# Fetching 14 groups of rows one row at a time on SyncE's and ScalarE's queues instead of by GpSimd's gathers

## The diff under test

In stages e1 and e2b groups 35, 70, 105, 140 and 175, in stages e3a and e3b groups 70 and 140, are left out of GpSimd's gather loop. Their rows go to one further buffer (`extra`, in the place of `xts`), and are fetched one row at a time by direct transfers: for each of 128 lanes an engine loads four row numbers from a small array in DRAM (`extra_index`, stored there beforehand by SyncE) to registers, and issues four transfers of one row each. In e1 and e2b SyncE takes lanes 0 to 63 and ScalarE lanes 64 to 127; in e3a and e3b SyncE takes all. The buffer is free for the next fetch once the group before it that used it is summed; the first fetch of a stage waits for the stage's group 0. In e2b ScalarE's fetch stands behind its self copies in program order.

```diff
+        EVERY = {"e1": 35, "e2b": 35, "e3a": 70, "e3b": 70}
+        EXTRA = {s: [EVERY[s] * (j + 1) for j in range((NG - 1) // EVERY[s])] for s in EVERY}
+        extra_index = {s: dram(f"extra_index_{s}", [P, len(EXTRA[s]) * G]).bitcast(i32) for s in ("e1", "e2b", "e3a")}
+        extra_index["e3b"] = extra_index["e3a"]
...
+        extra = xts[:, :, :].rearrange("p a b -> p (a b)")[:, 0:G * 264].rearrange("p (g w) -> p g w", g=G)
...
         def gathered(s, n, h):
 
-            return 16 * G * (NG // R) * turn[s] + (16 * G // R) * (n - h) + 16 * G
+            earlier = sum(len([m for m in range(h, NG, R) if not is_extra(x, m)]) for x in STAGES[:turn[s]])
+            return 16 * G * (earlier + len([m for m in range(h, n + 1, R) if not is_extra(s, m)]))
+
+        def after_rows(eng, s, n, h):
+
+            if is_extra(s, n):
+                each = 16 * P * G // len(FETCHERS[s]) * (EXTRA[s].index(n) + 1)
+                for who in FETCHERS[s]:
+                    after(eng, f"extra_{s}_{who}", each)
+            else:
+                after(eng, of(s, f"rows_ready{h}"), gathered(s, n, h))
+
+        def rows_of(s, n, h):
+            return extra if is_extra(s, n) else rows4[:, h, :, :]
+
+        FETCHERS = {"e1": ("sp", "act"), "e2b": ("sp", "act"), "e3a": ("sp",), "e3b": ("sp",)}
+
+        def store_extra_index(sp, s, slots, words, word):
+
+            with nc.allow_non_contiguous_dma(reason="one word an edge of a few tiles, once"):
+                for j, n in enumerate(EXTRA[s]):
+                    sp.dma_start(extra_index[s][:, j * G:(j + 1) * G],
+                                 slots[:, n * G * words:(n + 1) * G * words].rearrange("p (g w) -> p g w", w=words)[:, :, word])\
+                        .then_inc(sem(f"index_stored_{s}"), 16)
+
+        def fetch_extra(eng, kind, who, s, table, width):
+
+            share = P // len(FETCHERS[s])
+            first_lane = FETCHERS[s].index(who) * share
+            after(eng, f"index_stored_{'e3a' if s == 'e3b' else s}", 16 * len(EXTRA[s]))
+            with eng.Fori(0, len(EXTRA[s])) as j:
+                for p in range(first_lane, first_lane + share):
+                    _, at = nc.values_load_multi_w_load_instructions(
+                        extra_index[s][p:p + 1, bass.ds(j * G, G)], engines=(kind,), min_val=0, max_val=table.shape[0] - 1,
+                        skip_runtime_bounds_check_because="a row's number, as the gathers take it")
+                    if p == first_lane:
+                        after(eng, "group_sum", j * (SUMS[s] * EVERY[s]) + (sums0[s] + SUMS[s]))
+                    for k in range(G):
+                        eng.dma_start(extra[p:p + 1, k, 0:width], table[bass.ds(at[k], 1), :])\
+                            .then_inc(sem(f"extra_{s}_{who}"), 16)
 
         def gather_loop(pool, s, table, width, slots, words, word, free):
 
             for n in range(NG):
                 h = n % R
+                if is_extra(s, n):
+                    continue
                 free(n, h)
...
@@ sum_pe
-                after(pe, f"rows_ready{h}", gathered(s, n, h))
-                sum_group(pe, s, n, h, width, lambda k: rows[:, h * G + k, 0:width])
+                after_rows(pe, s, n, h)
+                sum_group(pe, s, n, h, width, lambda k: rows_of(s, n, h)[:, k, 0:width])
...
@@ sync
                 w_load(0, 0)
                 w_load(1, 1)
+                store_extra_index(sp, "e1", sd_i, KD, 0)
+                for h in range(2):
+                    sp.wait_ge(sem(f"top_stored{h}"), TOP_STORED[h])
+                fetch_extra(sp, mybir.EngineType.SP, "sp", "e1", table1, C)
...
+                sp.wait_ge(sem("gs_decoded"), 3)
+                store_extra_index(sp, "e2b", ss_i, KS, 1)
+                store_extra_index(sp, "e3a", ss_i, KS, 0)
...
+                fetch_extra(sp, mybir.EngineType.SP, "sp", "e2b", table2b, C)
...
                 table_rows("t2", table3[0])
+                sp.wait_ge(sem("table_stored"), TABLE_STORED["t2"])
+                fetch_extra(sp, mybir.EngineType.SP, "sp", "e3a", table3[0], 2 * D)
                 table_rows("t3", table3[1])
+                sp.wait_ge(sem("table_stored"), TABLE_STORED["t3"])
+                fetch_extra(sp, mybir.EngineType.SP, "sp", "e3b", table3[1], 2 * D)
...
@@ scalar
                 top_rows_act(act)
+                act.wait_ge(sem("d1_out"), NB)
+                for h in range(2):
+                    act.wait_ge(sem(f"top_stored{h}"), TOP_STORED[h])
+                fetch_extra(act, mybir.EngineType.Activation, "act", "e1", table1, C)
...
                 for m in range(NB):
                     self_act(act, m)
+                act.wait_ge(sem("pb_mm"), NB * PAIRS)
+                after_backward_tables(act)
+                fetch_extra(act, mybir.EngineType.Activation, "act", "e2b", table2b, C)
```

## The computation

```python
# second layer (stage e1): rows of a sparsified projection, summed by destination
h_sparse = _maxk(feat @ W_neigh, 32)
summed = segment_sum(h_sparse[src], dst, num_segments=n)
# third layer, backward sum (stage e2b): rows of a projection for each edge type, summed by source
proj = jnp.einsum('ni,rio->rno', feat, Wb)
m = proj[etypes, dst] + backward_bias
m_backward = segment_sum(m * norm_b[:, None], src, num_segments=n)
# fourth layer, two attentions (stages e3a and e3b): keys and values of the column node of each edge
k = (embeds[cols] @ kT).reshape(-1, HEAD, hd)
v = (embeds[cols] @ vT).reshape(-1, HEAD, hd)
att = exp(clip(einsum('ehd,ehd->eh', q, k), -10, 10))   # normalized by its sum over the row node
agg = segment_sum((att[..., None] * v).reshape(-1, d), rows, num_segments=n)
```

## Baseline

| | us |
|---|---|
| median of 3 runs | 7235.03 |
| range of the runs | 7229.77 to 7239.6 |
| span of the profiled execution | 7230.2 |

### Profiler output for the unedited kernel

The page is one execution under the profiler, slowest core; times in us unless marked ns, Lnnn a source line. Parts: engine busy times, 40 slices in busy tenths (PEclk is TensorE's granted clock), DMA queues, the critical chain, the costliest instruction groups (busy, mean ns, idle before and its releaser), DMA issues.

```text
span 7230.2 us, 80704 instructions
## 1 busy us (share of the span) xinstructions
PE 4654.7 (64%) x17709; PEld 3315.1 (46%) x17709; DVE 4645.6 (64%) x11319; ACT 1217.5 (17%) x4097; POOL 5145.8 (71%) x5324
## 2 busy tenths in 40 slices
PE   4655555455555896777776555556666666666666
PEld 3433333333333343444444443335656665666655
DVE  7888888777785434555555444446666666666665
ACT  4666663000000100000000000002111112111113
POOL 4777772577777777777776777774777774777774
PEclk7677777777777998999998877777888887888887
DMA  4332222333333466555554333333333333333333
GB/s 104 60 59 56 55 55 35 99 105 106 105 98 102 116 160 147 158 156 157 157 158 109 105 105 105 105 106 85 104 104 104 104 104 83 104 103 104 104 104 78
DMA packets 499439, 753.28 MB, mean 104 GB/s; under 512 B 217890, under 2 KB 351256, under 8 KB 498712
## 3 DMA queue, kind: packets, MB, share of 16 engines
q0 software_dynamic: 236352, 604.00, 31.1%
q1 hardware_dynamic: 262616, 144.15, 7.5%
HBM read 622.95 MB, written 124.79 MB: 103 GB/s over the span
## 4 chain that ended last, share of the span: by engine, by line
PE 30%; issue 21%; POOL 18%; DVE 15%; DMA 6%; SPq 6%; DVEq 4%; ACT 1%; POOLq 0%; ACTq 0%
PE ps L336 19%; POOL rows L254 18%; DVE acc L313 7%; SPq L1539 5%; PE ps L2097 5%; PE ps L1031 4%; DVEq L310 3%; DMA rows<-table3b,slots_s 2%; DMA rows<-table,slots_d 2%; DMA rows<-table3a,slots_s 2%; DVE onehot L275 2%; DVEq L313 1%; SPq L1535 1%; DVE msg L1479 1%; DMA table2f<-big 1%
## 5 line engine op out<-in xcount | busy, mean ns | idle before, releaser
L313 DVE TENSOR_TENSOR acc<-acc,ps 128x256 f32 (+3 forms) x4992 | 1884.7, 378 | 1430.0 <-PE ps L336 953.6
L336 PE MATMUL ps<-rows,onehot 128*128 128x256 f32 (+1 forms) x4992 | 1587.9, 474 | 1217.1 <-issue 625.4
L254 POOL DMA_INDIRECT rows<-table,slots_d x1664 | 1623.4, 976 | 704.4 <-issue 536.8
L336 PEld LDWEIGHTS ps<-rows,onehot 128*128 128x128 f32 x4992 | 1114.9, 234 | 1769.7 <-issue 1176.7
L336 PE MATMUL ps<-msg,onehot 128*128 128x136 f32 (+1 forms) x4992 | 1292.0, 420 | 536.4 <-ACT msg L728 305.4
L336 PEld LDWEIGHTS ps<-msg,onehot 128*128 128x128 f32 x4992 | 989.2, 255 | 829.2 <-DVE msg L751 398.0
L254 POOL DMA_INDIRECT rows<-table3b,slots_s x832 | 809.3, 973 | 269.4 <-issue 196.8
L254 POOL DMA_INDIRECT rows<-table3a,slots_s x832 | 804.7, 967 | 269.8 <-issue 194.9
L254 POOL DMA_INDIRECT rows<-table2b,slots_s x832 | 795.9, 957 | 272.6 <-issue 222.4
L254 POOL DMA_INDIRECT rows<-table2f,slots_d x832 | 793.7, 954 | 262.0 <-issue 219.3
L1458 DVE TENSOR_TENSOR big<-ps,rows 128x512 f32<-128x512 f32 x416 | 287.6, 691 | 736.8 <-DMA rows<-table3b,slots_s 368.8
(11 more groups left out here) (309 smaller groups left out, 4473.5 us busy)
## 6 DMA issues: line engine op xcount, KB each, us to landing
table2f<-big SPq DMA_DIRECT2D x80, 640.0 KB
table2b<-msg SPq DMA_DIRECT2D x200, 256.0 KB, 2.8
rows<-table,slots_d POOLq DMA_INDIRECT x1664
slots_d<-recs_d SPq DMA_DIRECT2D x832, 2.5 KB
rows<-table2f,slots_d POOLq DMA_INDIRECT x832
rows<-table2b,slots_s POOLq DMA_INDIRECT x832
rows<-table3a,slots_s POOLq DMA_INDIRECT x832
rows<-table3b,slots_s POOLq DMA_INDIRECT x832
```

What stands on the lines that cost most here:

```text
L254: nc.gpsimd.indirect_dma_start(out=rows[:, j, 0:width], out_offset=None, in_=table[:, :], in_offset=bass.IndirectOffsetOnAxis(ap=slots[:, ...
L313: added = nc.vector.tensor_tensor(acc[:, bass.ds(b * width, width)], acc[:, bass.ds(b * width, width)], sum_of(s, n, k, width), ALU.add)
L336: last = nc.tensor.matmul(sum_of(s, n, k, width), onehot[:, h, k, :], rhs(k), start=True, stop=True)
```

## Timing with the edit

Slower: a run takes 20.1% more time than it did.

| | us |
|---|---|
| before, median of 4 runs | 7233.44 |
| after, median of 4 runs | 8689.44 (8684.36 to 8692.29) |
| ratio | 1.2008, 95% interval 1.1992 to 1.2024 |
| span of the profiled execution, before and after | 7230.2 and 8688.5 |

What follows compares the result with a forecast made beforehand. GpSimd's gathers were taken to set the pace in all four changed stages. Removing 14 groups gave -70 us and the backward sum's late fetch +110 us, so +40 us: 7275 us, range 7180 to 7510.

Steps and rivals of the forecast that it cites:

- the price of a lane: Row fetches on SyncE and ScalarE: 2.46 us for four transfers, so 157 us per 64 lanes, under 175 us.
- the forecast's +40: Whole kernel: 70 us of GpSimd gathers removed, 110 us of standing still added in the backward sum, net +40 us.
- the longer tail: All fetches: slower loads from DRAM put a lane above 2.73 us, every fetch late; past +250 us at 2.9 us.
- The late start of ScalarE: Backward sum: ScalarE's fetch starts behind 25 self copies, lands at about 4155 us; GpSimd stands still some 110 us.
- The saving: Four changed stages: 14 groups taken off GpSimd at 5.0 us each remove up to 70 us.
- The other side: Fetches: one-row transfers issue faster, lane about 1.2 us, wait some 30 us, 7195 us; faster by over 0.2%: 0.27.

## Afterwards

### Why the prediction was wrong

The forecast was 7275 us, 7180 to 7510; the time is 8689 us. The direction was right, the size was not.

**The main cause of the outcome.** A lane is one of the 128 rows of a tile; a fetch does the four tiles of a group, lane by lane. It must be there within the time that the gathers need for the groups between, 35 x 5.0 = 175 us for 64 lanes on each of two queues, or 350 us for 128 lanes on one: 2.73 us a lane. With a loop counter in the address of the row numbers, each lane first loads the array's pointer to a register (1.25 us), then the four numbers (0.66 us), and then issues four transfers (0.22 us each, and register instructions between them): 3.90 us a lane, 250 us for 64 lanes and 500 us for 128. All 14 fetches were late, each held TensorE or VectorE, and GpSimd stood still behind them for 1502 us more than before. With the loop written out, so that the pointer's load and its arithmetic vanish while all transfers stay, a lane took 2.53 us and the kernel 7293.5 us instead of 8689.4.

**The step that failed** was the price of a lane. It was taken as 2.46 us from another loop, SyncE's loading of slots in the first layer, whose numbers are read from SBUF and whose transfers are of 128 rows each, and set against 2.73 us: "So the fetches mostly keep up, with little slack". In that loop the load is short and the transfer long:

```profile
L1535 SPq TENSOR_LOAD <-big x208: 293/296/503, 68.3 to 577.7; - x104
```

Here it was the other way round. Less the load of 0.30 us, the 2.46 us leave 0.54 us for each transfer with its register instructions. In the changed kernel 2.2 us of a lane passed before its first transfer (the two loads alone are 1.91 us, six times 0.30), and the other 1.7 us give 0.42 us a transfer. So the transfers cost less than assumed, and the loads and their arithmetic put the lane 1.17 us over its limit.

The margin was 0.27 us a lane, and a price carried over from another kind of load decides nothing at such a margin; it should have made the range wider. Beyond 2.73 us each further microsecond a lane costs 64 us for each of 10 fetches and 128 us for each of 4, about 1150 us in all, so the time has a cliff on one side of the likeliest case. By this estimate 3.90 us a lane give 1350 us on top of the forecast's +40, where 1456 were measured.

**What the forecast saw and did not weigh.** It named a load from DRAM slower than one from SBUF as the longer tail, with +250 us at 2.9 us a lane. That is the mechanism that came, only at 3.90 us a lane, and the range ended at 7510. It did not see the second load, of the pointer; the loop with its counter in a DRAM address stands in the diff. Nor was SBUF the quick source it seemed: with the row numbers loaded from the slots in SBUF instead, one load took 1.05 us on SyncE and the kernel 7606.7 us.

**The late start of ScalarE** in the backward sum, put at some 110 us, was right in kind and in size once a lane took about what was forecast. ScalarE reaches its fetch only behind 25 self copies. With the loop written out this is the one long wait left, 115.4 us on GpSimd, and taking that first group back to the gathers as well brought the kernel from 7293.5 to 7176.8 us.

**The saving** of 5.0 us a group is real in the main where nothing is late: in that last kernel 13 groups gave 52 us of the 65 forecast, and its 7176.8 us are 0.7% less than the 7228.9 us of the kernel before, run beside it. It came out smaller in the kernel of 7293.5 us too, which is why that one lies 65 us above the kernel before and not 40: the second layer ended 19 us earlier where 25 were forecast, the two attentions were 10 us shorter in all where 20 were, and the backward sum was 91 us longer where -25 + 110 = 85 were.

**The other side** (a lane of 1.2 us, 7195 us) did not come: a transfer of one row is indeed cheaper to issue than one of 128, 0.225 against 0.333 us, but the loads alone take 1.91 us.

What is shown is that the time of a lane against its limit is the cause, and that the pointer's load is the part that the forecast lacked: without it, with all transfers kept, 96% of the loss is gone. It is not the only part whose removal does this. With both loads kept and one transfer of four issued, a lane took 2.53 us as well, and the kernel 7293.2 us in a single run. It is not shown why the pointer's load takes 1.1 to 1.3 us, and whether a part of it is a wait for the transfers ahead; no run separates the two.

### What to carry to other kernels

When work is moved to an idle queue to relieve a bottleneck, compute the time between its deadlines and the price of one unit of it, instruction by instruction, loads to registers first. Here 3.90 us a lane against a limit of 2.73 turned a saving of 5 us a group into a stall of 75 us for each fetch of 64 lanes and 150 us for each of 128. In this kernel an address that held both a DRAM tensor and a loop counter loaded a pointer at each use: look for loads named `_ptr` in the trace, and write the loop out if it is short. Look also at what stands ahead of the new work in its engine's program order, since that sets its first deadline.

### What the runs showed of the hardware

- On SyncE and ScalarE a load of four adjacent words from DRAM to registers took 0.66 to 0.72 us (medians) where it followed the pointer's load and 0.74 to 0.80 us where it came right behind transfers; the pointer's load took 1.05 to 1.30 us.
- A load from SBUF was not always quick: four adjacent words of partition 0 took 0.296 us on SyncE, four words three or five apart in a lane's own partition 1.05 us on SyncE and 1.13 us on ScalarE, more than four adjacent ones from DRAM. Whether the stride or the partition does it was not tried.
- Issuing one row of 1 KB took 0.225 us on SyncE and 0.213 us on ScalarE, against 0.333 us on SyncE for one of 128 short rows. The first transfer of one row after a load took longer: 0.25 to 0.27 us on SyncE and 0.45 us on ScalarE.
- With both queues issuing transfers of one row beside them, the gathers on GpSimd kept medians of 946 to 949 ns, 946 ns without.
